# Chunk 0 of a fused mixing, attention and expert kernel: other order of the first products, two affine steps on VectorE, last step by batch half

**Profiler page.** How to read it: one execution, slowest core, us unless ns; L and a number is a source line. 1 busy time by engine, 2 the same in 40 slices (tenths; PEclk the granted TensorE clock), 3 DMA queues, 4 the chain that set the end, 5 groups by cost and what they waited for, 6 DMA issues and landing times.

```text
span 164.7 us, 3957 instructions
## 1 busy us (share of the span) xinstructions
PE 155.4 (94%) x1243; PEld 149.4 (91%) x1243; DVE 132.7 (81%) x586; ACT 81.0 (49%) x183; POOL 49.9 (30%) x85
## 2 busy tenths in 40 slices
PE   7898899999999999999999999999999999999960
PEld 7777588999999999999999999999999999999960
DVE  2767889899989889899988798987797988786452
ACT  3240835865483459348542575366626473434210
POOL 6304552342333335035503062307150333101001
PEclk9999999999999999999999999999999999999998
DMA  3439910000000000000000011000200001100001
GB/s 82 111 71 326 281 45 0 0 0 4 4 0 4 2 0 6 0 0 0 4 2 0 4 32 34 0 6 0 64 0 4 2 0 32 36 0 9 29 0 32
DMA packets 8436, 5.04 MB, mean 31 GB/s; under 512 B 1624, under 2 KB 7904, under 8 KB 8416
## 3 DMA queue, kind: packets, MB, share of 16 engines
q1 hardware_dynamic: 8352, 4.79, 10.5%
q0 software_dynamic: 64, 0.00, 0.0%
HBM read 3.74 MB, written 1.05 MB: 29 GB/s over the span
## 4 chain that ended last, share of the span: by engine, by line
PE 76%; DVE 8%; SPq 5%; DMA 4%; issue 3%; ACT 1%; POOLq 0%; POOL 0%; DVEq 0%
PE D L613 34%; PE Z L599 8%; PE Z L600 7%; PE Z L601 7%; PE KR L457 5%; DMA w_sb<-in_L_ffn_w 4%; PE AT L457 4%; PE QK L457 3%; PE TV L457 2%; SPq L198 2%; PE Z L590 1%; PE Z L594 1%; PE Z L591 1%; PE AT L454 1%; SPq L189 1%
## 5 line engine op out<-in xcount | busy, mean ns | idle before, releaser
L613 PE MATMUL D<-w_sb,hid 128*128 128x128 f32 x512 | 65.8, 276 | 0.0
L613 PEld LDWEIGHTS D<-w_sb,hid 128*128 128x128 f32 x512 | 61.7, 192 | 0.2
L427 ACT ACTIVATE hid<-Z 128x512 f32<-128x512 f32 x64 | 38.0, 597 | 40.9 <-PE D L613 25.9
L935 DVE SCALAR_TENSOR_TENSOR res<-D,gates,res 128x128 f32<-128x128 f32 x128 | 38.8, 345 | 12.7 <-PE D L613 11.5
L248 POOL TENSOR_TENSOR rstd<-var_eps,neg_half 128x2 f32<-128x2 f32 (+1 forms) x32 | 25.4, 795 | 42.8 <-DVE var_eps L659 42.4
L599 PE MATMUL Z<-x_hi,w_hi 128*128 128x256 f32 x112 | 36.0, 322 | 0.1
L600 PE MATMUL Z<-x_lo,w_hi 128*128 128x256 f32 x112 | 31.5, 281 | 0.0
L601 PE MATMUL Z<-x_hi,w_lo 128*128 128x256 f32 x112 | 31.4, 281 | 0.0
L599 PEld LDWEIGHTS Z<-x_hi,w_hi 128*128 128x128 f32 x112 | 21.2, 189 | 0.9 <-issue 0.3
L600 PEld LDWEIGHTS Z<-x_lo,w_hi 128*128 128x128 f32 x112 | 21.2, 189 | 0.2
L601 PEld LDWEIGHTS Z<-x_hi,w_lo 128*128 128x128 f32 x112 | 21.1, 189 | 0.0
(11 more groups left out here) (115 smaller groups left out, 245.8 us busy)
## 6 DMA issues: line engine op xcount, KB each, us to landing
x_rows<-in_L_attn_x SPq DMA_DIRECT2D x8, 128.0 KB, 3.9
w_sb<-in_L_ffn_w SPq DMA_DIRECT2D x1, 1024.0 KB, 7.2
out<-res SPq DMA_DIRECT2D x8, 128.0 KB, 1.8
att_w<-in_L_ffn_in_proj_w SPq DMA_DIRECT2D x1, 192.0 KB
mix_w<-in_L_attn_Wk SPq DMA_DIRECT2D x1, 64.0 KB, 2.0
mix_w<-in_L_attn_Wv SPq DMA_DIRECT2D x1, 64.0 KB, 2.3
mix_w<-in_L_attn_Wr SPq DMA_DIRECT2D x1, 64.0 KB, 2.2
mix_w<-in_L_attn_Wo SPq DMA_DIRECT2D x1, 64.0 KB, 2.2
```

The lines of the kernel that those rows point to most:

```text
L427: nc.scalar.activation(hid[:, k % HG, :, :].rearrange("p t n -> p (t n)"), Z[k % 2][:, :], ACT.Gelu).then_inc(hid_set, 1)
L613: last = nc.tensor.matmul(D[k % 2][:, b * P:(b + 1) * P], hid[:, k % HG, t, b * P:(b + 1) * P], w2_sb[:, e, t, :], start=(t == 0), stop=(t ...
L935: last = dve.scalar_tensor_tensor(out=res[:, c, b, :], in0=D[k % 2][:, n * P:(n + 1) * P], scalar=gates[:, c, b, e:e + 1], in1=res[:, c, b ...
```

**Starting point.**

| what | value |
|---|---|
| median of 3 runs | 167.15 us (167.04 to 167.42) |
| profiled execution: its own time | 166.39 us |
| profiled execution: span of the trace | 164.7 us |
| TensorE products, busy | 155.4 us (94%), 1243 instructions |
| VectorE, busy | 132.7 us (81%) |
| ScalarE, busy | 81.0 us (49%) |
| GpSimd, busy | 49.9 us (30%) |
| chain that ended last | TensorE 76%, VectorE 8%, issue of transfers 5%, transfers 4% |

**Reference program.**

```python
# block 1: time mixing
xn = layernorm(x, gamma, beta)
k, v, r = xn @ Wk.T, xn @ Wv.T, xn @ Wr.T
td, tf = sigmoid(time_decay), sigmoid(time_first)
kv = k * v
csum = cumsum(kv * td ** t, axis=1)              # over the 1024 steps
wkv = tf * kv + td * shifted(csum)
x = layernorm(x + (sigmoid(r) * wkv) @ Wo.T)
# block 2: x.shape is (s=2, b=1024, h): attention goes over the 2 rows of s, causal
hn = layernorm(x, ln1_w, ln1_b)
q, k, v = split(hn @ in_proj_w.T + in_proj_b)
x1 = x + softmax(causal(q @ k.T / sqrt(8))) @ v @ out_proj_w.T + out_proj_b
hn2 = layernorm(x1, ln2_w, ln2_b)
gates = top2(softmax(hn2 @ router_w.T))
y = sum_e gates[e] * (gelu(hn2 @ w1[e]) @ w2[e])
out = layernorm(x + x1 + y)
```

**Modification.**

- TensorE runs ten `keep_busy` products ahead of the first turn (seven before), and other numbers of them at the other places; the key product comes ahead of the value product; `fold_att_bias` comes behind `make_mix(0)`.
- For chunk 0, `xnT` and `hn2T` are written by VectorE. `hn2` is turned twice, once into `D[0]` for ScalarE's `x_hi` and once into `AT` for VectorE's `hn2T`.
- The first decayed product waits for three of the six steps of the decay table; the other doublings stand between the steps of chunk 0's recurrence. The variances of chunk 0 signal singly. The load of `out_b_rows` is issued ahead of the column loads.
- The last `down`, `add`, statistics, output rows and store go by batch half, the second half from a bank of its own and with a store issued by ScalarE.
- The orders of all four engines' calls are other ones. Their beginnings and ends are shown.

```diff
+    FIRST_STEPS = 1 + (TB // SCAN).bit_length() - 1
...
             sp.dma_start(rout_w[:, :], router_w).then_inc(ld_att_w, 16)
+            sp.dma_start(out_b_rows[:, :], ...).then_inc(ld_cols, 16)
             for v, col in ((ln1_w, LN1W), ...):
                 sp.dma_start(col, column(v)).then_inc(ld_cols, 16)
-            sp.dma_start(out_b_rows[:, :], ...).then_inc(ld_cols, 16)
...
-            for c in range(NC):
+            for c in range(NC - 1):
                 sp.wait_ge(out_set, c + 1)
                 sp.dma_start(out_view[:, c], res[:, c]).then_inc(stored, 16)
-            sp.wait_ge(stored, 16 * NC)
+            sp.wait_ge(last_set, 1)
+            sp.dma_start(out_view[:, NC - 1, 0], res[:, NC - 1, 0, :]).then_inc(stored, 16)
+            sp.wait_ge(stored, 16 * (NC + 1))
# GpSimd
-            constants(); identity(); load_decay(); ...
-            rstd0(1); negate_mean(0); rstd1_first(); rstd1_second(); shifts(0); xb_rows(0); rstd0(2); wkv_ins(1)
+            constants(); load_decay(); identity(); ...
+            rstd0(1); negate_mean(0); rstd1_first(); rstd1_second(); wkv_ins(1); shifts(0); xb_rows(0); res_rows(0)
+            rstd2(0); negate_mean(1); rstd1(1); shifts(1); rstd0(2); ...
# ScalarE
+            def high_x_first():
+                act.wait_ge(hn2_turned_first, 1)
+                affine(x_hi[:, 0, :], D[0][:, 0:N], LN2W, LN2B).then_inc(x_hi_set, 1)
...
+            def store_last():
+                act.wait_ge(last_set, 2)
+                nc.scalar.dma_start(out.rearrange("b (c p) h -> p c b h", p=P)[:, NC - 1, 1],
+                                    res[:, NC - 1, 1, :]).then_inc(stored, 16)
...
-            mix_weights(); xnT_cols(0); k_copy(0); att_weights(); rout_weights(); r_gate(0); value_out_weights()
-            high_w1(0); xnT_cols(1); hnT_cols(0); xp_rows(0); q_copy(0); high_w1(1); k_copy(1); score_tanh(0)
-            high_w1(2); r_gate(1); high_w1(3); hn2T_cols(0); high_x(0); logits_copy(0); gelu(0); gelu(1)
-            route_tanh(0); hn_rows(1); xp_rows(1); hnT_cols(1); xnT_cols(2); gelu(2); q_copy(1); gelu(3); ...
+            mix_weights(); k_copy(0); att_weights(); r_gate(0); rout_weights(); value_out_weights(); xnT_cols(1)
+            k_copy(1); r_gate(1); hnT_cols(0); xp_rows(0); q_copy(0); high_w1(0); high_w1(1); score_tanh(0)
+            high_w1(2); high_w1(3); high_x_first(); hn_rows(1); xp_rows(1); logits_copy(0); hnT_cols(1); gelu(0)
+            xnT_cols(2); route_tanh(0); q_copy(1); gelu(1); gelu(2); k_copy(2); score_tanh(1); gelu(3); ...
# TensorE
             def turn_hn2(c):
                 pe.wait_ge(hn2_set, c + 1)
+                if c == 0:
+                    pe.wait_ge(rout_wT_set, 1)
+                    for b in range(B):
+                        last = turn(D[0][:, b * P:(b + 1) * P], hn2[:, 0, b, :])
+                    last.then_inc(hn2_turned_first, 1)
...
+            def down_last(b):
+                k = NC * E - 1
+                pe.wait_ge(hid_set, k + 1)
+                if b == 0:
+                    pe.wait_ge(y_set, k - 1)
+                else:
+                    pe.wait_ge(kv_set, NC)
+                for t in range(FT):
+                    last = nc.tensor.matmul((D[1], TV)[b][:, 0:P], hid[:, k % HG, t, b * P:(b + 1) * P],
+                                            w2_sb[:, E - 1, t, :], start=(t == 0), stop=(t == FT - 1))
+                last.then_inc(down_done, 1)
...
-            begin_busy(7); turn_mix_weights(); turn_xn(0); keep_busy(3); make_v(0); make_k(0); turn_att_weights()
-            turn_rout_weights(); make_r(0); fold_value_out(); keep_busy(4); fold_att_bias(); keep_busy(1)
-            make_mix(0); keep_busy(8); turn_xn(1); keep_busy(1); turn_hn(0); make_v(1); make_qo(0); make_kv(0)
-            make_k(1); make_score(0); make_r(1); make_att(0); keep_busy(14); turn_hn2(0); keep_busy(1); make_mix(1)
-            make_logits(0); up(0); up(1); up(2); up(3); turn_xn(2); down(0); turn_hn(1); down(1); make_qo(1)
+            begin_busy(10); turn_mix_weights(); turn_xn(0); keep_busy(2); make_k(0); make_v(0); turn_att_weights()
+            make_r(0); turn_rout_weights(); fold_value_out(); keep_busy(8); make_mix(0); fold_att_bias(); turn_xn(1)
+            keep_busy(2); make_k(1); make_v(1); make_r(1); keep_busy(1); turn_hn(0); keep_busy(2); make_qo(0)
+            make_kv(0); keep_busy(1); make_score(0); make_mix(1); keep_busy(1); make_att(0); keep_busy(13)
+            turn_hn2(0); keep_busy(2); make_logits(0); up(0); turn_hn(1); up(1); turn_xn(2); make_qo(1); up(2)
+            make_kv(1); make_k(2); make_v(2); make_score(1); up(3); up(4); make_att(1); make_r(2); up(5); down(0)
...
-            down(62); down(63)
+            down(61); down(62); down_last(0); down_last(1)
# VectorE
+            def xnT_first():
+                dve.wait_ge(ld_mix_cols, 2 * 16)
+                dve.wait_ge(xn_turned, 1)
+                dve.tensor_scalar(xnT[:, 0, :], TV[:, 0:N], GAMMA, BETA, ALU.mult, ALU.add).then_inc(xnT_first_set, 1)
...
             def wkv_in_first():
-                dve.wait_ge(tab_step, TAB_STEPS)
+                dve.wait_ge(tab_step, FIRST_STEPS)
...
+            def hn2T_first():
+                dve.wait_ge(ld_cols, 7 * 16)
+                dve.wait_ge(hn2_turned, 1)
+                dve.tensor_scalar(hn2T[:, 0, :], AT[:, 0:N], LN2W, LN2B, ALU.mult, ALU.add).then_inc(hn2T_first_set, 1)
...
-            decay_begin(); decay_double(1); decay_double(2); decay_double(3); decay_double(4); decay_double(5)
-            stats0(1); kv_product(0); wkv_in_first(); scan(0); wkv_sum(0); mix_gated(0); att_bias_rows()
-            moments0(1); variance0(1); u_sum(0); stats1(0); moments1(0); variance1(0); xn_rows(1); hn_first()
-            low_w1(0); low_w1(1); stats0(2); hd_cols(0); moments0(2); variance0(2); stats0(3); qk_product(0)
-            moments0(3); x1_begin(0); stats2_of(0, 0); pv_product(0); moments2_of(0, 0); kv_product(1); low_w1(2)
-            x1_end(0); stats2_of(0, 1); moments2_of(0, 1); variance2(0); scan(1); hn2_rows(0); wkv_sum(1)
-            mix_gated(1); low_w1(3); low_w1(4); low_x(0); u_sum(1); stats1(1); moments1(1); variance1(1); low_w1(5)
-            route_top(0); xn_rows(2); route_less(0); low_w1(6); ...
+            xnT_first(); decay_begin(); stats0(1); decay_double(1); moments0(1); decay_double(2); kv_product(0)
+            variance0(1); wkv_in_first(); decay_double(3); scan(0); decay_double(4); wkv_sum(0); decay_double(5)
+            mix_gated(0); xn_rows(1); u_sum(0); att_bias_rows(); stats1(0); moments1(0); variance1_first()
+            variance1_second(); kv_product(1); hn_first(); scan(1); hd_cols(0); wkv_sum(1); stats0(2); qk_product(0)
+            mix_gated(1); x1_begin(0); low_w1(0); pv_product(0); stats2_of(0, 0); low_w1(1); x1_end(0)
+            moments2_of(0, 0); stats2_of(0, 1); u_sum(1); moments2_of(0, 1); stats1(1); variance2(0); moments1(1)
+            low_w1(2); variance1(1); low_w1(3); hn2_rows(0); low_w1(4); low_w1(5); hn2T_first(); moments0(2)
+            low_x(0); variance0(2); low_w1(6); low_w1(7); stats0(3); xn_rows(2); ...
...
-            add(61); add(62); add(63); stats3(7); moments3(7); variance3(7); out_rows(7)
+            variance3(6); out_rows(6); add(57); add(58); add(59); add(60); add(61); add(62); add_last(0)
+            add_last(1); stats3_last(0); stats3_last(1); moments3_last(0); moments3_last(1); variance3(7)
+            out_last(0); out_last(1)
```

More of the change, by code:

```diff
@@ L160, in build @@
         ln2_moments = [sem(f"ln2_moments{b}") for b in range(B)]
+        xnT_first_set, hn2T_first_set, var1_second_set = (
+            sem(n) for n in ("xnT_first_set", "hn2T_first_set", "var1_second_set"))
+        hn2_turned_first = sem("hn2_turned_first")
+        last_set = sem("last_set")
+        last_y = [sem(f"last_y{b}") for b in range(B)]
+        last_stats = [sem(f"last_stats{b}") for b in range(B)]
         out_set, stored = sem("out_set"), sem("stored")
@@ L292, in wkv_ins @@
                 assert c > 0
+                if c == 1:
+                    pool.wait_ge(tab_step, TAB_STEPS)
                 pool.wait_ge(kv_set, c + 1)
@@ L351, in xnT_cols @@
             def xnT_cols(c):
[L352 to L353 removed]
+                assert c > 0
                 act.wait_ge(xn_turned, c + 1)
@@ L434, in _ @@
[L434 to L448, removed]
@@ new lines, in _ @@
+            high_w1(2); high_w1(3); high_x_first(); hn_rows(1); xp_rows(1); logits_copy(0); hnT_cols(1); gelu(0)
+            xnT_cols(2); route_tanh(0); q_copy(1); gelu(1); gelu(2); k_copy(2); score_tanh(1); gelu(3); r_gate(2)
+            gelu(4); gelu(5); xnT_cols(3); gelu(6); hn2T_cols(1); high_x(1); gelu(7); logits_copy(1); k_copy(3)
+            route_tanh(1); gelu(8); hn_rows(2); xp_rows(2); gelu(9); hnT_cols(2); gelu(10); q_copy(2); r_gate(3)
+            score_tanh(2); gelu(11); gelu(12); gelu(13); gelu(14); hn_rows(3); hn2T_cols(2); xp_rows(3); high_x(2)
@@ new lines, in _ @@
```

(117 more changed lines are left out.)

83 lines of the change are left out of this document (27 added, 56 removed).

**Predicted.** With TensorE almost never idle from the first expert product on, that product's start, new gaps behind it and the tail were taken to set the end: 1.3 - 0.6 + 0.35 = about 1.05 us gained, so 166.1 us, range 164.9 to 167.5.

**After the run.**

| what | before | after |
|---|---|---|
| median | 167.09 us of 4 runs (166.96 to 167.42) | 163.34 us of 4 runs (163.32 to 163.43) |
| profiled execution: its own time | 166.39 us | 163.33 us |
| its span | 164.7 us | 161.5 us |
| first expert product starts | 26.51 us | 25.43 us |
| from there to the start of the last product | 132.42 us | 131.01 us |

A forecast was written before the change was run, and what follows sets the result against it.

The forecast's parts named there:

- New gaps behind the first expert product: TensorE behind the first expert product: gelu(0) and turn_xn(2) wait behind other calls, costing 0.6 us.
- The start: Up to the first expert product, at 26.51 us before: it comes 1.3 us earlier in sum.
- the key product: Chunk 0's start: putting the key product first takes 0.86 us off its copy.
- xnT on VectorE: Chunk 0's start: xnT on VectorE runs beside ScalarE's weight copy; part of kv_product(0) coming about 1.6 us earlier.
- `make_mix(1)` drawn forward: Ahead of the first expert product: drawing this call forward adds about 0.3 us to the start's gain.
- kv_product(0) 1.6 us earlier: Chunk 0's start: kv_product(0), at 10.01 us before, comes about 1.6 us earlier.
- About 1 us of it given back to the decay doublings: Chunk 0's recurrence: three of five doublings, 1.76 us together, now stand among it and cost about 1 us.
- ScalarE 0.5 us freed against 0.5 us extra on VectorE ahead of hn2: On the way to hn2, at 24.02 us before: ScalarE freed of about 0.5 us, VectorE gets as much extra.
- Two turns with x_hi and hn2T on two engines save 0.4 us: From hn2 to the first expert product, 2.5 us before: turning twice and sharing between two engines saves 0.4 us.
- Three fillers bring the fast pace some 3 us sooner: TensorE's beginning: three more fillers close 0.66 us of idle time; turn maybe 0.8 us later, fast pace 3 us sooner.
- The tail: Behind the last product: half the last addition moves under it and stores use two queues, saving 0.35 us.
- The opposing case: Clock no sooner, three fillers cost 0.8 us, gaps reach 1.5 us: ends near 167.9 us; chance of slower 0.18.

**Why the prediction was right in direction and wrong in size.**

The forecast was 166.1 us, range 164.9 to 167.5; measured were 163.34. The gain was 3.75 us where 1.05 were forecast. The gain has three parts. The first is a start shorter by about 1.7 us (an estimate: 3.75 less the other two), which needs the bias load issued earlier and the bias product put behind `make_mix(0)`: with both put back the changed kernel took 2.03 us more. The second, which the prediction had with the wrong sign, is 1.41 us of short TensorE waits removed by the new order of the calls behind the first expert product. The third is the last step by batch half, 0.67 us.

- **New gaps behind the first expert product, put at 0.6 us of cost: wrong, and the largest error.** Only the first few products behind it were looked at, and the reordering of the other 131 us was taken as neutral because TensorE has almost no idle time there (busy over 99% of it by the profile). The stretch fell from 132.42 to 131.01 us with the same 1110 products. With the old order of calls put back there, and start and last step left changed, it took 132.42 us again and the kernel 164.74, 1.40 more. One such wait: with the old order chunk 2's score product started 0.35 us behind the product ahead of it, because VectorE wrote its input `qk` behind three other calls; with the new order it started 0.12 us behind. The forecast gap is there (in the trace after, the turn of chunk 2's xn starts 0.38 us behind a product whose like follow each other by 0.12), but the waits removed elsewhere outweigh it. This step is 2.0 of the 2.7 us of the error.
- **The start, put at 1.3 us: right in sign, 1.08 us in the traced pair and about 1.7 us by the medians; its mechanism was incomplete, and that its sum came near is partly luck, as the misses of its terms (the next four points) cancel.** The prediction named the clock, the key product, xnT on VectorE, freed time on ScalarE and `make_mix(1)` drawn forward. It passed over the load that an earlier `make_mix(0)` runs into: the bias rows landed at 12.64 us in the kernel before, and the bias product that needs them stood ahead of `make_mix(0)`. With ten fillers alone in the kernel before, kv_product(0) came 1.2 us earlier and the time stayed at 167.15 us (ratio 1.0007). With the bias load and product alone put back, the changed kernel took 165.37 us, 2.03 more, and its first expert product came at 27.44 us. The kernel before with ten fillers, the bias load and product moved and the first cast of w1 put later took 165.69 us, 1.0 less; three of its six executions took 165.41 to 165.46, which is what the change's start would give there (163.34 + 1.41 + 0.67 = 165.42, an estimate). The key product first and the work moved to VectorE thus add some 0.3 us by the medians.
- **kv_product(0) 1.6 us earlier: about right, 1.88 measured** (10.01 to 8.13 us).
- **About 1 us of it given back to the decay doublings: mis-sized.** From the start of kv_product(0) to that of the gated mix it is 2.61 us before and 2.87 after, 0.26 us more, although the three doublings last 1.09 us together: each runs largely in the time in which the next step waits for the one before it.
- **ScalarE 0.5 us freed against 0.5 us extra on VectorE ahead of hn2: the net was a cost.** From `make_mix(0)` to hn2 it is 10.73 us before and 11.43 after, 0.7 us more.
- **Two turns with x_hi and hn2T on two engines save 0.4 us: wrong, nothing.** From the start of hn2 to the first expert product it is 2.49 us before and 2.52 after, though `make_mix(1)` had also left this stretch; the second turn and the wait for VectorE's hn2T took it back.
- **Three fillers bring the fast pace some 3 us sooner: it came 5.5 us sooner in the traced pair, but not by the fillers' doing alone.** The changed kernel with seven fillers, idle 0.78 us ahead of the turn, was at the fast pace behind it too; two of its four executions took 1.5 us more. Over the eight traces the fast pace began at 4.1 and 10.1 us in the two with seven fillers, and at 4.5 to 7.2 in the six with ten; products of the constant tile ran from 1.05 us on in all of them. By the Trainium skill, "TensorE: Matmul & The Clock Gate", section "What's actually happening", the lower clock is the default and activity releases it, at a point that varies by 500 ns either way. The traces agree on the first part; the six with ten fillers spread over 2.7 us, and the measurement decides.
- **The tail, put at 0.35 us: right mechanism, 0.67 measured** (5.74 to 5.07 us from the last product's start). The additions and statistics end 0.37 us sooner, the steps to the output rows 0.08, and from the rows' start to the end of the stores 0.22. Five traces with this last step show 5.05 to 5.08, three with the old one 5.72 to 5.74. The old last step was not put back alone in the changed kernel.

The opposing case, the fillers costing 0.8 us with no earlier clock, did not appear in the traced pair: twenty passes took 4.14 us, not the 4.8 of the prediction's pace, and the turn moved by only 0.16 us. Where the fast pace came later, at 6.2 to 7.2 us, the turn came at 5.48 us, 0.41 later than before.

**What to carry to other kernels.**

Before crediting a shorter chain, list every load whose first user stands in some engine's order ahead of the chain's next step, with its landing time: the gain ends at the latest of them, and a product that no one needs yet is best put behind. The Trainium skill, "DMA: Bandwidth & Descriptors", section "Rules for kernel authors", says it for the load, issue early and wait late; here moving both the issue and the wait was worth 2.03 us. And a TensorE that the page calls full can still hold waits: compare the starts of equal sets of products between two traces before calling a reordering neutral. Here 1.41 us lay in such waits.

**What the runs showed of the hardware.**

- The same broadcast load of 64 KB took 2.4 to 2.8 us from issue to landing in the five traces that issue it at about 6.1 us. In the three that issue it at about 8.9 us, 0.5 us ahead of the 1 MB load of w1, it took 3.8, 4.4 and 5.1 us. The load of w1 landed anywhere from 14.9 to 17.5 us.
- In one trace, of the kernel before with ten fillers, waiting 3.4 us for that load cost TensorE more than the wait: the granted clock fell to 0.50 (1.2 GHz) and was so from 15.0 to 18.3 us, although products ran without a gap in that stretch.
- The page's clock row shows 9 from the first slice in the kernel before, while its 128-column passes start 213 ns apart up to about 10 us and 112 ns behind it: early on, the clock has to be read off the starts.
